# Linear attention's second norm folded into the projection's weights and ScalarE's scale, with the stages placed anew

## The edit

The stage SCALED, its tiles `xsr` and `xnT` and its semaphore `xs_ready` go. The norm's weight is multiplied into the rows of the transposed weights of q, k and v once, at the start; for that the fourth part of the set-up, which brings the weight into a column, comes first. The RMS factor of a row becomes the `scale` of the three activations that read the projection. Every place in the tables is another number; only one of the tables is shown.

```diff
-LINEAR_AT = ((SCALED, -3.73208), (NORMED, -1.79933), (PROJECTED, -0.04574), (PRODUCTS, 0.87703), (MEANS, 1.65644),
-    (SEGMENTS, 3.72075), (WEIGHTS, 4.64815), (PREFIX0, 4.82835), (GATES, 6.00301), (PREFIX1, 5.16158), (NUMERATOR,
-    6.03076), (STATES, 5.75666), (RETRIEVE0, 7.27610), (RETRIEVE1, 7.83667), (RETRIEVED, 9.66245), (TURN_Q,
-    4.24118), (AVERAGED, 6.52106), (DIVIDED, 9.75886), (OUTPUT, 10.67884))
+LINEAR_AT = ((NORMED, -1.09176), (PROJECTED, -0.10590), (PRODUCTS, 1.90556), (MEANS, 1.19178), (SEGMENTS, 3.53557),
+    (WEIGHTS, 4.66615), (PREFIX0, 4.82856), (GATES, 6.09640), (PREFIX1, 5.15231), (NUMERATOR, 6.26788), (STATES,
+    6.30568), (RETRIEVE0, 7.34515), (RETRIEVE1, 7.53449), (RETRIEVED, 9.03913), (TURN_Q, 4.53138), (AVERAGED,
+    6.52802), (DIVIDED, 9.00910), (OUTPUT, 10.97893))
...
-    for j in range(4):
+    for j in (3, 0, 1, 2):
         yield (SETUP, 0, j)
...
# ScalarE
                 elif stage == NORMED:
                     bank = job.take(act)
-                    act.activation(xT[:, :], bank[:, 0:P], ACT.Copy)
-                    act.activation(xnT[:, :], bank[:, P:2 * P], ACT.Copy, scale=nw_col).then_inc(freed["xT_ready"], 1)
+                    act.activation(xT[:, :], bank[:, 0:P], ACT.Copy).then_inc(freed["xT_ready"], 1)
                 elif stage == PROJECTED:
                     bank = job.take(act)
                     need(act, pv_ready, i)
-                    act.activation(qk_exp[:, :], bank[:, 0:2 * D], ACT.Exp)
-                    act.activation(qk_pos[:, :], bank[:, 0:2 * D], ACT.Relu)
+
+                    act.wait_ge(xh_ready, i // HT + 1)
+                    rms = rms_all[:, i:i + 1]
+                    act.activation(qk_exp[:, :], bank[:, 0:2 * D], ACT.Exp, scale=rms)
+                    act.activation(qk_pos[:, :], bank[:, 0:2 * D], ACT.Relu, scale=rms)
                     need(act, freed["avg_read"], i)
-                    act.activation(v_t[:, :, 0:DK], bank[:, 2 * D:3 * D].rearrange("p (h v) -> p h v", v=DK), ACT.Copy)\
+                    act.activation(v_t[:, :, 0:DK], bank[:, 2 * D:3 * D].rearrange("p (h v) -> p h v", v=DK), ACT.Copy, scale=rms)\
                         .then_inc(freed["qkexp_ready"], 1)
...
# VectorE
-                    if j == 0:
+                    if j == 3:
                         dve.wait_ge(ld_w, 16 * N_LOADS)
                     bank = job.take(dve)
                     if j == 0:
-                        ins = nc.vector.tensor_copy(flat(wT[:, 0:3, :]), bank[:, 0:3 * P])
+
+                        dve.wait_ge(freed["bank_read"], 1)
+                        ins = nc.vector.tensor_scalar(flat(wT[:, 0:3, :]), bank[:, 0:3 * P], nw_col, None, ALU.mult)
...
-                elif stage == SCALED:
-                    nc.vector.tensor_scalar(xsr[:, :], xs_all[:, i // TILES % 3, i % TILES, :], rms_all[:, i:i + 1], None,
-                                            ALU.mult).then_inc(xs_ready, 1)
...
# TensorE
                 elif stage == NORMED:
-                    pe.wait_ge(xs_ready, i + 1)
-                    pe.transpose(bank[:, 0:P], xs_all[:, i // TILES % 3, i % TILES, :], ident[:, :])
-                    full(pe.transpose(bank[:, P:2 * P], xsr[:, :], ident[:, :]), stage)
+                    pe.wait_ge(xs_done, i // HT + 1)
+                    full(pe.transpose(bank[:, 0:P], xs_all[:, i // TILES % 3, i % TILES, :], ident[:, :]), stage)
                 elif stage == PROJECTED:
                     pe.wait_ge(freed["xT_ready"], i + 1)
-                    full(mm(bank[:, 0:3 * D], xnT[:, :], flat(wT[:, 0:3, :])), stage)
+                    full(mm(bank[:, 0:3 * D], xT[:, :], flat(wT[:, 0:3, :])), stage)
```

More of the change, by code:

```diff
@@ L60 @@
     "scores", "weigh", "summed", "sums", "differ", "maximum", "split", "turn", "load_pair", "load_rows", "values")
-(SCALED, NORMED, PROJECTED, PRODUCTS, MEANS, SEGMENTS, WEIGHTS, GATES, PREFIX0, PREFIX1, STATES, RETRIEVE0, RETRIEVE1,
+(NORMED, PROJECTED, PRODUCTS, MEANS, SEGMENTS, WEIGHTS, GATES, PREFIX0, PREFIX1, STATES, RETRIEVE0, RETRIEVE1,
  NUMERATOR, RETRIEVED, TURN_Q, AVERAGED, DIVIDED, OUTPUT) = (
-    "scaled", "normed", "projected", "products", "means", "segments", "weights", "gates", "prefix0", "prefix1",
+    "normed", "projected", "products", "means", "segments", "weights", "gates", "prefix0", "prefix1",
     "states", "retrieve0", "retrieve1", "numerator", "retrieved", "turn_q", "averaged", "divided", "output")
@@ L93 @@
          EXPERT: "y_ready"}
[L96 to L101, removed]
@@ L102 @@
-SUMMED_AT = 7.64700
-SUMS_AT = 7.98957
-LINEAR_AT = ((SCALED, -3.73208), (NORMED, -1.79933), (PROJECTED, -0.04574), (PRODUCTS, 0.87703), (MEANS, 1.65644),
-    (SEGMENTS, 3.72075), (WEIGHTS, 4.64815), (PREFIX0, 4.82835), (GATES, 6.00301), (PREFIX1, 5.16158), (NUMERATOR,
-    6.03076), (STATES, 5.75666), (RETRIEVE0, 7.27610), (RETRIEVE1, 7.83667), (RETRIEVED, 9.66245), (TURN_Q,
-    4.24118), (AVERAGED, 6.52106), (DIVIDED, 9.75886), (OUTPUT, 10.67884))
[L109 to L113, removed]
@@ L114 @@
-EXPERTS_AT = (15.48971, 16.77473, 17.00125, 18.48091, 20.46489, 20.49302, 21.44502, 21.94541, 22.64379, 22.77107,
[5 rows of a table removed]
[L121 to L156, removed]
@@ L157 @@
-LAST_EXPERTS_AT = (17.04049, 17.56218, 18.45016, 18.68020, 20.17025, 20.78165, 23.11897, 24.03428, 24.23939,
[5 rows of a table removed]
-LATE_GATHER_AT = (-3.51760, -1.49832, 2.81329, 3.52754, 4.94288, 5.32116, 6.14894, 8.92444)
-LATE_FINAL_AT = ((LOAD_FINAL, 0, -1.72757), (SILU, 0, 3.20678), (DIVIDE, 0, 5.59426), (DIVIDE, 1, 6.04494), (DIVIDE,
-    2, 6.08690), (DIVIDE, 3, 8.92379), (SILU, 1, 8.98444), (FINAL, 0, 9.41561), (DIVIDE, 4, 10.26420), (DIVIDE, 5,
-    12.14676), (DIVIDE, 6, 12.30074), (DIVIDE, 7, 12.45368), (STORE, 0, 15.29574), (FINAL, 1, 17.59086), (STORE, 1,
-    18.69862))
@@ L168 @@
-LAST_FINAL_AT = ((LOAD_FINAL, 0, 65.38628), (SILU, 0, 65.50746), (DIVIDE, 0, 66.55821), (DIVIDE, 1, 67.45048),
-    (DIVIDE, 2, 67.60278), (DIVIDE, 3, 67.98638), (SILU, 1, 68.22503), (FINAL, 0, 72.44739), (DIVIDE, 4, 72.89270),
-    (DIVIDE, 5, 73.21102), (DIVIDE, 6, 75.19706), (DIVIDE, 7, 76.09571), (STORE, 0, 76.13991), (FINAL, 1, 76.81665),
-    (STORE, 1, 80.95286))
+SCORES_AT = ((-0.50129, -0.43096), (-0.08483, 0.68247), (1.01970, 1.61860), (2.81476, 3.42363), (4.57651, 4.82180),
+    (4.87122, 5.11977), (5.52522, 5.98479), (6.44419, 7.06645))
@@ new lines @@
+WEIGH_AT = (0.62080, 2.73584, 3.49002, 4.79201, 5.04858, 5.86162, 7.13555, 7.39952)
+DIFFER_AT = (-0.68265, -0.42455, 0.38743, 1.33504, 3.36112, 4.44931, 4.84765, 5.18099)
+MAXIMA_AT = (-0.54460, -0.05721, 0.89345, 2.76269, 3.48411, 4.80005, 4.87928, 5.41159)
+PAIR_AT = ((LOAD_PAIR, 3.89341), (VALUES, -1.36418), (SPLIT, 5.72320), (TURN, 6.45012), (LOAD_ROWS, 6.56743))
+SUMMED_AT = 7.47480
+SUMS_AT = 7.84211
+LINEAR_AT = ((NORMED, -1.09176), (PROJECTED, -0.10590), (PRODUCTS, 1.90556), (MEANS, 1.19178), (SEGMENTS, 3.53557),
+    (WEIGHTS, 4.66615), (PREFIX0, 4.82856), (GATES, 6.09640), (PREFIX1, 5.15231), (NUMERATOR, 6.26788), (STATES,
+    6.30568), (RETRIEVE0, 7.34515), (RETRIEVE1, 7.53449), (RETRIEVED, 9.03913), (TURN_Q, 4.53138), (AVERAGED,
+    6.52802), (DIVIDED, 9.00910), (OUTPUT, 10.97893))
@@ new lines @@
+ROUTE_AT = ((SHIFT, 0, -4.31489), (TURN_ON, 0, -0.00263), (MIX, 0, 0.93239), (NORM2, 0, 1.88846), (NORM2, 1,
+    2.71563), (NORM2, 2, 3.08901), (NORM2, 3, 3.92988), (NORM2, 4, 4.18394), (NORM2, 5, 4.20323), (NORM2, 6,
+    4.82985), (NORM2, 7, 5.25821), (TURN_Z, 0, 6.05837), (LOGITS, 0, 6.90524), (TOP, 0, 7.86359), (TOP, 1, 8.15936),
+    (RANKS, 0, 9.56446), (OWNERS, 0, 11.54631), (SCATTER, 0, 11.67132), (SCATTER, 1, 11.69213), (SCATTER, 2,
+    12.83248), (SCATTER, 3, 12.93220), (PICK, 0, 13.07080), (TURN_EW, 0, 13.64866), (BIAS2, 0, 18.54518))
@@ new lines @@
+EXPERTS_AT = (14.68700, 15.97352, 18.31472, 18.85744, 19.88583, 20.06852, 22.09993, 22.28921, 22.53931, 22.64422,
[5 rows of a table added]
+LAST_LINEAR_AT = (((NORMED, -2.80763), (PROJECTED, 0.31915), (PRODUCTS, 0.90002), (MEANS, 0.84546), (SEGMENTS,
+    1.01539), (WEIGHTS, 3.01690), (PREFIX0, 2.99265), (GATES, 3.49971), (PREFIX1, 3.49366), (NUMERATOR, 3.95097),
+    (STATES, 5.41381), (RETRIEVE0, 5.82371), (RETRIEVE1, 8.77019), (RETRIEVED, 8.94010), (TURN_Q, 6.76809),
+    (AVERAGED, 8.94122), (DIVIDED, 10.73313), (OUTPUT, 11.08465)), ((NORMED, 4.01938), (PROJECTED, 9.11632),
+    (PRODUCTS, 10.56049), (MEANS, 10.05738), (SEGMENTS, 10.68021), (WEIGHTS, 11.13909), (PREFIX0, 11.66441), (GATES,
+    12.42577), (PREFIX1, 12.26475), (NUMERATOR, 13.14968), (STATES, 12.83411), (RETRIEVE0, 13.86708), (RETRIEVE1,
+    14.94904), (RETRIEVED, 15.41051), (TURN_Q, 11.48779), (AVERAGED, 13.98288), (DIVIDED, 15.85529), (OUTPUT,
+    16.54477)), ((NORMED, 12.91296), (PROJECTED, 15.75143), (PRODUCTS, 16.28250), (MEANS, 16.30695), (SEGMENTS,
+    17.03960), (WEIGHTS, 17.69990), (PREFIX0, 17.72695), (GATES, 18.61273), (PREFIX1, 17.76101), (NUMERATOR,
```

(54 more changed lines are left out.)

## The program it belongs to

```python
xn = _layernorm(x)                                  # (4, 1024, 128)

def attn(x, norm_w, Wq, Wk, Wv, Wo, Wu):            # x is xn here
    n = x * rsqrt(mean(x * x, -1) + 1e-6) * norm_w  # the second norm
    q, k, v = n @ Wq.T, n @ Wk.T, n @ Wv.T          # 16 heads of 8
    pq, pk = elu(q) + 1.0, elu(k) + 1.0
    ...                                             # causal sums by segments of 32 rows
    u = x @ Wu.T                                    # the unscaled x: gates over segment means
    ...
    return gate_current * x_out + h_retrieved

s = attn(xn, ...)
g = silu(ffn(xn, ...))                              # softmax attention, top-2 of 8 experts
return x + s * g
```

## The kernel as it stood

| what | value |
|---|---|
| median of 3 runs | 1546.31 us (1540.66 to 1547.85) |
| the profiled execution's own time | 1529.95 us |
| its span | 1528.2 us |
| TensorE matmul busy | 1243.9 us (81%) |
| ScalarE busy | 1022.8 us (67%) |
| VectorE busy | 948.8 us (62%) |
| GpSimd busy | 553.5 us (36%) |
| mean granted TensorE clock | 0.899 |
| chain that ended last | TensorE 51%, VectorE 23%, ScalarE 9%, issue 7%, GpSimd 7%, DMA 2% |

### Profiler output for the unedited kernel

One profiled execution on the slowest core, in us unless ns is written; L12 is line 12 of the kernel. 1 busy time (PEld: TensorE's weight loads), 2 busy tenths in 40 slices (PEclk: granted clock), 3 DMA queues, 4 the chain that ended last, 5 costly groups with the idle time before them and its releaser, 6 DMA issues.

```text
span 1528.2 us, 25577 instructions
## 1 busy us (share of the span) xinstructions
PE 1243.9 (81%) x7741; PEld 569.1 (37%) x7741; DVE 948.8 (62%) x3249; ACT 1022.8 (67%) x2145; POOL 553.5 (36%) x682
## 2 busy tenths in 40 slices
PE   3288878888899989977899989978899999757991
PEld 2011212133344444323344444323344444435770
DVE  7445665476567665588767665588555554695555
ACT  0288787975777878865777878865688888413540
POOL 4200203013423252544523252544522222757456
PEclk9589899996899999987999999987899999958995
DMA  2220112000224223200324223210332222115531
GB/s 78 88 69 14 42 42 89 14 14 11 90 82 128 84 89 109 74 28 12 103 80 127 86 77 117 71 31 10 101 87 83 79 81 64 44 40 154 170 95 40
DMA packets 136507, 110.68 MB, mean 72 GB/s; under 512 B 11011, under 2 KB 116404, under 8 KB 136372
## 3 DMA queue, kind: packets, MB, share of 16 engines
q1 hardware_dynamic: 130644, 99.08, 21.9%
q0 software_dynamic: 4096, 8.40, 1.8%
q10 hardware_dynamic: 1632, 1.57, 0.3%
HBM read 79.00 MB, written 29.62 MB: 71 GB/s over the span
## 4 chain that ended last, share of the span: by engine, by line
PE 51%; DVE 23%; ACT 9%; issue 7%; POOL 7%; DMA 2%; SPq 1%; DVEq 0%; POOLq 0%; ACTq 0%
PE psum L1497 47%; DVE diff L1294 7%; ACT ebuf L975 4%; POOL z_rows L851 4%; ACT diff L994 3%; DVE prod L1160 2%; DVE xh L1136 1%; POOL y_rows L862 1%; ACT hid L1011 1%; DVE prodr L1160 1%; PE psum L1586 1%; DVE acc L1483 1%; PE psum L1573 1%; DVE z L1420 1%; DMA qs<-mrows 1%
## 5 line engine op out<-in xcount | busy, mean ns | idle before, releaser
L975 ACT ACTIVATE ebuf<-psum 128x512 f32<-128x512 f32 x1024 | 553.0, 617 | 72.5 <-PE psum L1497 68.5
L1294 DVE CUSTOM_DVE_ANT_0 diff<-psum,diff 128x512 f32<-128x512 f32 x504 | 327.8, 688 | 285.2 <-PE psum L1497 155.6
L1497 PE MATMUL psum<-ks,qs 48*128 48x512 bf16 x1024 | 224.5, 419 | 126.0 <-DVE mtop L1294 51.6
L994 ACT ACTIVATE diff<-psum 128x1024 f32<-128x1024 f32 x252 | 261.0, 1036 | 73.7 <-PE psum L1497 56.3
L1497 PE MATMUL psum<-ebuf,vbuf 128*32 128x512 f32 x2048 | 300.5, 662 | 0.6
L1497 PE MATMUL psum<-qs,ks 51*128 51x512 bf16 x1024 | 250.2, 406 | 23.6 <-ACT ebuf L975 16.4
L1497 PEld LDWEIGHTS psum<-ks,qs 48*128 48x128 bf16 x1024 | 51.6, 94 | 363.3 <-issue 131.6
L871 POOL COPY vbuf<-v_all 128x64 f32<-128x64 f32 x64 | 13.1, 235 | 391.2 <-ACT ot L988 391.1
L918 POOL TENSOR_TENSOR prod<-prod 128x512 f32<-128x512 f32 x32 | 40.8, 1274 | 284.5 <-DVE prod L1160 284.4
L1011 ACT ACTIVATE hid<-psum,b_tile 128x128 f32<-128x128 f32 x368 | 104.8, 369 | 36.7 <-PE psum L1497 35.9
L1497 PEld LDWEIGHTS psum<-qs,ks 51*128 51x128 bf16 x1024 | 64.4, 95 | 174.2 <-ACT ebuf L975 119.1
(11 more groups left out here) (264 smaller groups left out, 1863.2 us busy)
## 6 DMA issues: line engine op xcount, KB each, us to landing
w_buf<-in_L_ffn_W_dram SPq DMA_DIRECT2D x160, 256.0 KB
qs<-qk_parts SPq DMA_DIRECT2D x64, 96.0 KB
ks<-qk_parts SPq DMA_DIRECT2D x64, 96.0 KB
ebuf<-in_L_ffn_W_dram SPq DMA_DIRECT2D x24, 256.0 KB, 3.5
rows_in<-z_rows SPq DMA_DIRECT2D x44, 128.0 KB, 2.1
y_rows_dram<-rows_out SPq DMA_DIRECT2D x44, 128.0 KB, 1.8
qk_parts<-parts SPq DMA_DIRECT2D x14, 384.0 KB, 3.2
qk_parts<-parts SPq DMA_DIRECT2D x14, 256.0 KB, 3.1
```

Of the source, the lines that this page charges most:

```text
L975: act.activation(ebuf[:, g % 2, 2 * half + hd, :], score[n % SCORE_BANKS][:, :], ACT.Exp, scale=ATT_SCALE).then_inc(exp_done, 1)
L994: act.activation(diff_of(i, j), bank[:, 0:2 * HALF].rearrange("p (a n) -> p a n", a=2), ACT.Relu)\
L1294: ins = nc.vector.tensor_tensor_reduce(more[:, hd, :], bank[:, hd * HALF:(hd + 1) * HALF], more[:, hd, :], 1.0, LOWEST, ALU.add, ALU.max, ...
L1497: return pe.matmul(dst, lhsT, rhs, start=first, stop=last, **kw)
```

## A guess before measuring

TensorE was taken to set the pace where 24 of 32 tiles run, ScalarE close behind. Transposes (6.6 us) and half the copies (4.3 us) gave 11 us, nothing for the last 8 tiles: 1535 us, range 1511 to 1555 us.

## Measured

Faster: a run takes 0.92% less time than it did.

The changed kernel takes 1527.27 us (median of 19 runs, 1515.78 to 1537.98), the kernel before 1543.61 us (19 runs, 1528.52 to 1551.97): a ratio of 0.9908, with an interval of 0.9885 to 0.993. About 14 us are gained (0.0092 x 1544 us). The profiled execution of the changed kernel took 1522.61 us, with a span of 1520.9 us and a mean granted clock of 0.886. The profiled execution of before (1529.95 us) was one of the fastest of its kernel, so its trace lies only 7.3 us above, and single stretches are compared with care.

What follows compares the result with a forecast made beforehand.

Steps and rivals of the forecast that it cites:

- the sum: Gain counted on the path: 6.6 us of TensorE transposes plus 4.3 us of ScalarE copies, first 24 tiles, together 11 us.
- the transposes of the first 24 tiles: TensorE, where it sets the pace: one removed transpose of 0.273 us for each of 24 tiles, 6.6 us.
- about half of their ScalarE copies: ScalarE, close behind TensorE: half of 24 removed copies of 0.361 us each counted on the path, 4.3 us.
- riding along for nothing: ScalarE: the row's factor rides on three activations that ran before, adding no instruction to a tile; no cost counted.
- have no row to price it: Whole program: new places move every stage, unpriced; this widens the range by more than the 11 us sum itself.
- The two stretches from which the sum was argued: 850 to 1000 and 1150 to 1300 us: TensorE sets the pace, busy 136.9 and 138.5 of 150 us.
- The feared way to a slower end: After 1300 us, scatters, sums and expert matmuls collide on GpSimd and TensorE, costing 20 us where 11 are gained: 1555 us.

## Review

### Why the prediction had the right time for the wrong reason

The forecast was 1535 us, 11 us faster; measured were 1527.27 us against 1543.61, a ratio of 0.9908. The time lies in the range, and the direction is right. The mechanism is not, and that the two times lie close is luck: the gain that was added up was not there, and one that was not priced had about its size.

**The main cause of the gain is the new order of the stages, not the fold.** The old code, with every transpose, copy and scaling still in, took 1525.74 us at the new places, a ratio of 0.989 (0.9855 to 0.9925). The fold at the old places took 1548.99 us, 1.0043 (1.0016 to 1.0069): slower than before. The gain of the whole change, 0.9908 (0.9885 to 0.993), is the gain of the order alone, within the intervals; at the new places the fold can have given at most some 4 us.

**The step that failed** is the sum. It took 6.6 us for the transposes of the first 24 tiles and 4.3 us for about half of their ScalarE copies, at the full duration of each instruction, and nothing for what the fold adds.

- The copies: a removed copy freed ScalarE for 0.25 us, the distance to the next start, and not for its duration of 0.36 us. The scale, which was counted as riding along for nothing, made each of the three activations hold ScalarE about 0.1 us longer, 0.3 us for a tile. The fold took no work off ScalarE: its busy time went from 1022.8 to 1023.3 us with the fold alone. The 4.3 us were not there.
- The transposes: one holds TensorE about 0.11 us, the distance between the starts of two, and not its duration of 0.27 us, so that 24 of them come to 2.6 us at full clock, not 6.6. Of the time of four added transposes for each tile (about 14 us) some 7.5 us came through (2 to 13 us), which would make the 32 removed ones worth about 2 us. The fold at the old places did not show them.
- That ScalarE's work sets part of the pace found no support: 28 us more of it, as four more copies for each tile, cost nothing that can be seen (0.9902 with them, 0.9908 without).

**That the new places "have no row to price it"** was true and was put to the wrong use: what could not be priced went into the width of the range and was the whole effect. No row of the trace of before would have priced it. But its page showed that the granted clock stood under full in many slices, and a row by unit would have shown that the third unit of each later sequence took 44.7 to 47.0 us at a clock of 0.83 to 0.91: a place where another order had something to win. The two stretches from which the sum was argued, 850 to 1000 us and 1150 to 1300 us, are ones at full clock.

**What the new order does, as far as the runs settle it.** In the third softmax unit of each later sequence TensorE does 270 to 272 matmuls in either order. In the old one it did them with the granted clock at half for part of the time and took 46.5, 47.0 and 44.7 us; in the new one the clock stays at 0.99 to 1.00 and they take 41.6, 42.2 and 41.2 us. In the old order a fall came after 16 products with 8-row weights for the experts' biases, in all nine such units of three traces; in the new order, with the same products, in one of twelve. When the products were replaced by eight transposes with all 128 rows, at the same place but 1.09 us long instead of 2.05, the third units of the old order came down to 42.4, 42.4 and 42.3 us, and the kernel of before got faster by 0.39% (0.01 to 0.77%), about 6 us. Up to 4 us of that can be the shorter work, so it is not shown that these falls are a part of the 14 us, nor how large. Moving only this stage to its new place did not prevent the fall and made the kernel slower, 1.0088 (1.0053 to 1.0123).

Nor does the new order spend less time at half clock on the whole. The mean granted clock was 0.888 in 24 runs before and 0.887 in 19 after, and in the two traces 0.899 and 0.886: the third units spent less time at half clock and others more, units 16 and 24 of the 32 (numbered from 0) among them: 47.6 us each at 0.89 before, 50.6 us at 0.81 after. Between runs on one chip, the old code at the new places had a mean clock of 0.892 against 0.888 for before. Among the 24 runs of before there, a clock higher by 0.001 went with a time shorter by 0.9 us; by that estimate the clock is worth about 3 us of the gain. The units 27 to 30, at full clock in both orders, took 155.0 us before and 151.8 us after, and 155.2 us with the fold at the old places, 151.8 us with the old code at the new ones; what shortens them was not isolated. So that the order makes the gain is shown; by which waits it makes it stays open for the most part.

**Why the fold alone was slower** is not settled either. The work that it saves is small, as the sum above shows. Its runs had a mean clock of 0.884, against 0.888 for before on the same chip, and by the estimate of 0.9 us for 0.001 that goes with about 4 of the 6 us between the means of the two sets. Why the clock was lower is not known. It is not simply that less work on TensorE lowers it: with four transposes added to the changed kernel the clock was 0.896, but with four copies added on ScalarE, and nothing on TensorE, it was 0.896 too. No run held the clock fixed.

**The feared way to a slower end**, that scatters, sums and expert matmuls would be in each other's way after 1300 us, did not come: from the last softmax unit to the end it took 209.7 us before and 208.9 us after. Its kind is real, though. With only the new places of routing, experts and final stages the kernel took 1580.05 us (1.0251), with only those of the softmax units, linear attention and norms 1606.93 us (1.0441).

### What to carry to other kernels

When a change brings less work and a new order at once, forecast the order as the larger unknown, and measure the two apart before crediting the work: here the work was worth about nothing and the order everything. Price an instruction by the distance from its start to the next start on its engine, not by its duration, and look in the trace for what an operand that rides along costs. Then add several copies of the instruction and see what share of their time comes through. Cut the trace into the units of the loop and set their times beside their granted clock: units that do the same work at a lower clock are where an order can win.

### What the runs showed of the hardware that was not expected

TensorE's clock fell to half while the engine was occupied. The Trainium skill ("TensorE: Matmul & The Clock Gate", section "HAM oscillation — how this bites in real kernels") puts such falls down to gaps in which the engine waits. In this case the fall came after 2.05 us of uninterrupted products with 8-row weights, and the longest wait of TensorE in the 8 us ahead of it was 0.50 us. With 128-row transposes of 1.09 us in their place three units went from a granted clock of 0.83, 0.85 and 0.91 to 0.94, 1.00 and 0.95. Whether the rows, the number or the length of the products mattered is not shown.

TensorE's busy time can't be compared between traces of different clocks. With 128 transposes more it was busy 1252.0 us in a trace at 0.899, against 1252.4 us without them in one at 0.886; with four copies more on ScalarE instead, in a trace at 0.896, it was busy 1243.1 us.

An activation whose scale is a column of SBUF took longer than one without: in the trace of before, the Exp of 128x256 had a median of 430 ns (min/median/max in ns),

```profile
L1027 ACT ACTIVATE qk_exp<-psum x32: 383/430/433, 311.0 to 1479.3; 128x256 f32<-128x256 f32 x32
```

and in the trace of after, with the row's factor as its scale, 474 ns:

```profile
L1024 ACT ACTIVATE qk_exp<-psum,rms_all x32: 457/474/509, 317.6 to 1471.4; 128x256 f32<-128x256 f32 x32
```

The Relu went from 445 to 467 ns and the copy of v from 352 to 369 ns, together 83 ns for a tile. These durations overlap and hide most of the cost. By the starts in the two timelines the three activations held ScalarE 0.68 us before and 0.98 us after, 0.3 us more for a tile, where the removed copy had held it 0.25 us.
